# An eight-core stack of two layers: side work of the expert stage is moved between units

### Which function is being tuned?

```python
x = _layernorm(x + _L0_attn_ref(x, ...))
x = _layernorm(x + _L0_ffn_ref(x, ...))
x = _layernorm(x + _L1_attn_ref(x, ...))
x = _layernorm(x + _L1_ffn_ref(x, ...))

# experts: gates, and 16 experts of width 64 beside a shared one
_, topk_idx = jax.lax.top_k(biased, TOP_K)
topk_w = topk_w / (topk_w.sum(-1, keepdims=True) + 1e-10)
for e in range(E):
    h = _silu(xf @ w1[e].T + b1[e]) * (xf @ w3[e].T + b3[e])
    y = y + gatew[:, e:e + 1] * (h @ w2[e].T + b2[e])

# ternary weights of the last feed-forward
def _quantize(W):
    gamma = jnp.mean(jnp.abs(W))
    return jnp.clip(jnp.round(W / (gamma + EPS)), -1.0, 1.0)
```

### What was edited?

Three placements move. `SPREAD` goes from 5 to 6, so that the spreading of the roots, the normed products, the taps and the residuals of the first seven tiles come one unit later (the own residual of tile 1 goes from POOL's unit 36 to 37, behind the Newton steps that POOL has in unit 37). The magnitudes of the ternary weights go from unit 44 to 42, their sum over the partitions from 46 to 47 and the scale from 47 to 48. The 19 gate operations of the last tile begin in unit 55 and run over ten units, where they began in 58 and ran over seven. No operation is added or taken away.

```diff
-        SPREAD = 5
+        SPREAD = 6
...
-                ("turn_gates", 4, 25, SPARE), ("turn_gates", 5, 65, SPARE), ("gam", 0, 46, SPARE),
+                ("turn_gates", 4, 25, SPARE), ("turn_gates", 5, 65, SPARE), ("gam", 0, 47, SPARE),
...
-        GATES_FROM, GATES_OVER = (None, 1, 58), (None, 20, 7)
+        GATES_FROM, GATES_OVER = (None, 1, 55), (None, 20, 10)
...
-                if v in (44, 45):
-                    ternary_sums(v - 44)
+                if v == 42:
+                    ternary_sums(0)
                 if v == 45:
+                    ternary_sums(1)
                     ternary_sums(2)
-                if v == 47:
+                if v == 48:
                     ternary_scale()
```

### What does the profiler show before the change?

How to read it: one execution, slowest core, us unless ns; L and a number is a source line. 1 busy time by engine, 2 the same in 40 slices (tenths; PEclk the granted TensorE clock), 3 DMA queues, 4 the chain that set the end, 5 groups by cost and what they waited for, 6 DMA issues and landing times.

```text
span 502.2 us, 6637 instructions; the slowest of 8 cores (500.0 to 502.2 us)
## 1 busy us (share of the span) xinstructions
PE 461.5 (92%) x1952; PEld 311.8 (62%) x1952; DVE 391.5 (78%) x625; ACT 250.9 (50%) x440; POOL 325.0 (65%) x317
## 2 busy tenths in 40 slices
PE   7698899999999998999999999988989869999896
PEld 5465555656464644556777777766765547867675
DVE  2879777889888989879988697768689984877443
ACT  1544344343453534246556556444546424557996
POOL 2869998889798979306757758684746735675000
PEclk9989999999999999999999999999899998999999
DMA  8720101010100000034322142231212212220001
GB/s 216 260 75 1 43 1 43 0 44 0 42 15 28 1 1 0 0 103 142 104 89 92 57 127 98 80 93 46 83 63 65 89 42 75 79 86 0 1 1 42
DMA packets 15638, 30.45 MB, mean 61 GB/s; under 512 B 3028, under 2 KB 4452, under 8 KB 15348
## 3 DMA queue, kind: packets, MB, share of 16 engines
q1 hardware_dynamic: 15044, 29.72, 18.9%
q10 hardware_dynamic: 432, 0.28, 0.3%
q0 software_dynamic: 128, 0.04, 0.0%
HBM read 29.21 MB, written 0.82 MB: 60 GB/s over the span
## 4 chain that ended last, share of the span: by engine, by line
PE 57%; DVE 24%; issue 7%; ACT 5%; POOL 4%; DMA 1%; DVEq 0%; POOLq 0%; ACTq 0%
PE bank L1264 12%; PE bank L1449 6%; PE bank L1451 5%; PE bank L1450 5%; PE bank L1293 4%; DVE work L2024 3%; DVE work L2031 3%; PE bank L1186 3%; PE bank L1169 2%; POOL h_lo L691 2%; PE bank L1290 2%; DVE work L2129 2%; DVE work L1771 2%; PE bank L1218 1%; PE bank L1329 1%
## 5 line engine op out<-in xcount | busy, mean ns | idle before, releaser
L691 POOL TENSOR_TENSOR h_lo<-work,h_hi 128x512 fp32r<-128x512 f32 x81 | 105.8, 1309 | 94.1 <-ACT h_hi L942 83.1
L1029 ACT ACTIVATE bank<-bank,vec 128x512 f32<-128x512 f32 x72 | 47.2, 656 | 64.9 <-PE bank L1451 64.9
L1449 PE MATMUL bank<-t_hi,w_lo 128*128 128x512 f32 x162 | 70.8, 437 | 1.2 <-DVE work L2024 0.9
L942 ACT ACTIVATE h_hi<-work 128x512 fp32r<-128x512 f32 x81 | 50.8, 627 | 31.1 <-DVE work L2031 27.1
L1451 PE MATMUL bank<-t_hi,w_hi 128*128 128x512 f32 x162 | 65.2, 402 | 0.0
L1450 PE MATMUL bank<-t_lo,w_hi 128*128 128x512 f32 x162 | 64.8, 400 | 0.0
L593 POOL TENSOR_TENSOR x<-work 128x1024 f32<-128x1024 f32 x28 | 54.9, 1961 | 13.4 <-issue 12.2
L2031 DVE TENSOR_TENSOR work<-work,bank 128x512 f32<-128x512 f32 x72 | 49.5, 687 | 3.3 <-ACT bank L1029 0.9
L593 POOL TENSOR_TENSOR work<-work 128x1024 f32<-128x1024 f32 x21 | 40.6, 1948 | 10.6 <-ACT work L761 5.3
L1449 PEld LDWEIGHTS bank<-t_hi,w_lo 128*128 128x128 f32 x162 | 31.3, 193 | 13.7 <-issue 3.1
L2024 DVE SCALAR_TENSOR_TENSOR work<-bank,vec,single_b 128x512 f32<-128x512 f32 x36 | 27.0, 750 | 14.7 <-PE bank L1451 10.8
(11 more groups left out here) (340 smaller groups left out, 1050.3 us busy)
## 6 DMA issues: line engine op xcount, KB each, us to landing
single_b<-gate_rows SPq DMA_DIRECT2D x72, 128.0 KB, 3.0
prod_b<-gate_rows SPq DMA_DIRECT2D x72, 128.0 KB, 2.9
xT<-in_keys_x SPq DMA_DIRECT2D x8, 512.0 KB, 3.8
x<-in_token_x SPq DMA_DIRECT2D x1, 1792.0 KB, 10.4
x<-in_w_moe SPq DMA_DIRECT2D x1, 1728.0 KB, 14.6
x<-in_token_x SPq DMA_DIRECT2D x1, 512.0 KB, 10.2
tern_w<-in_tern_w SPq DMA_DIRECT2D x1, 512.0 KB, 3.8
out<-work SPq DMA_DIRECT2D x4, 128.0 KB, 1.7
```

Source lines behind the costliest of these rows:

```text
L691: pl.tensor_tensor(h_lo[v % DEEP][:], hid[v % DEEP], h_hi[v % DEEP][:].bitcast(F32), ALU.subtract).then_inc(s("h_lo_done"), 1)
L942: a.activation(h_hi[v % DEEP][:], hid[v % DEEP], ACT.Copy).then_inc(s("h_hi_done"), 1)
L1029: a.activation(gate_bank(v), gate_bank(v), ACT.Silu, bias=vcol("b1", u)).then_inc(s("silu_done"), 1)
L1449: mm(to, w_lo[:, blk, :], hi, start=start, stop=False)
```

### How fast was the old version?

| what | value |
|---|---|
| median of 3 runs | 505.24 us (505.02 to 554.09) |
| profiled execution, its time | 504.36 us |
| profiled span, slowest core | 502.2 us (cores 500.0 to 502.2 us) |
| PE busy | 461.5 us (92%) |
| DVE busy | 391.5 us (78%) |
| POOL busy | 325.0 us (65%) |
| ACT busy | 250.9 us (50%) |
| chain that ended last | PE 57%, DVE 24%, issue 7%, ACT 5%, POOL 4% |
| expert stage | begins at about 223 us of the span |

### Did it help?

Change in run time: +1.7%.

The changed kernel takes 513.64 us (median of four, 512.66 to 515.06) against 505.41 us for the kernel before, beside it on the same chip: a ratio of 1.0171, 95% interval 1.0151 to 1.0191. It is 8.2 us slower; 502.7 us was forecast, at most 507.0.

The account below looks back on a forecast made before the run. PE was taken as busiest overall, but DVE as setting the pace in units 41 to 64. 505.2 - 2.5 (levelling) - 1.5 (root waits) + 1.5 (tile 1's residual) = 502.7 us, with 499.0 to 507.0 us eight times in ten.

Parts of the forecast that it names:

- DVE's copy of the residual in unit 38 would wait about 5.7 us longer for POOL: Tile 1's residual on POOL, behind unit 37's Newton steps: DVE stands until about 329.9 us, some 5.7 us longer.
- PE would lose only about 1.5 us of it: PE behind DVE's stall for tile 1's residual: about two units of lead leave a loss of about 1.5 us.
- levelling DVE: Units 41 to 64: heavy units hand DVE operations to lighter ones, winning back 2 to 3 us of PE's lacking time.
- The stretch from 348 to 354 us: Stretch just before units 41 to 64: DVE has slack there, busy 3.83 of 6 us.
- 1.5 us would come from shorter waits for the roots: Before the spreading: one unit more lets Newton steps finish; of PE's 4.4 us waits in five places, 1.5 us gained.
- The way to the other side: From unit 44 on DVE paces, so its 5.7 us stall is not made up; levelling gives little: about 507 us.

### Why was the prediction wrong?

The main cause: spreading the roots one unit later costs about 7.7 of the 8.2 us. With that number alone put back (`SPREAD` 5 instead of 6) the kernel took 505.9 us, against 513.6 us changed and 505.4 us before. The largest piece of the delay that it makes is tile 1, whose residual came to stand on POOL behind twelve small Newton operations; DVE, and through it PE, then stood, and PE's clock halved behind the gap. Of the 6.7 us by which the changed kernel is late at unit 41, 5.5 us went when tile 1 alone was put back to five units. The time then fell by only 2.5 us, as units 41 to 49 took 3.0 us more. All of tile 1's steps moved in that run, so the residual's own share is read from the timeline and was not isolated.

Times of units below run from DVE's first product of one unit to that of another, as the median over the cores. Point by point:

- That DVE's copy of the residual in unit 38 would wait about 5.7 us longer for POOL: the mechanism was right and the size somewhat too large (and the times given for it, 324.0 and 329.9 us, are 5.9 us apart). It waited 5.50 us instead of 0.80, so 4.7 us longer. That PE would lose only about 1.5 us of it, having two units of lead: this is the step that failed. PE waited 3.28 us for DVE on every core, and on the slowest one the granted clock was 0.67 and 0.50 in the eight microseconds from 332 us on, a cost that the sum left out. Units 38 to 41 took 11.9 us instead of 8.9. With tile 1 alone back at five units they took 8.4 us.
- Not seen: the third tap of the convolution left the unit of the shared expert (one DVE product instead of two) for the next one, for tile 0 and tile 1. In unit 28 PE waited 1.51 us for DVE, where it had waited 0.17 us. Units 27 to 38 took 31.0 us instead of 27.3; 2.0 us of this went with tile 1 put back, 1.7 us stayed with tile 0. No run moved the tap alone.
- Not seen: DVE's step that reads the sum of the ternary magnitudes and makes the scale of it also frees a bank that PE's first down product of tile 5 waits for. A scale one unit later was put at nothing; it made PE wait 2.4 to 3.2 us, and the clock halved behind it. With the sum and the scale put back by themselves the kernel took 509.8 us, 3.8 us less.
- That levelling DVE (moving its ternary and gate operations from full units to lighter ones) gives 2 to 3 us: too large, and in part another mechanism. With the spreading and the scale both put back, units 41 to 49 took 27.1 us instead of 28.9, and 57 to 64 24.1 instead of 25.3, but 49 to 57 28.8 instead of 27.4. On the median core it brought 1.9 us by unit 79 and 1.2 us of span, and nothing in the one time, 506.24 us. Of the 1.8 us in units 41 to 49, 1.2 us are in units 46 and 47, where PE's wait for DVE's sums of the magnitudes fell from 2.2 to 1.2 us.
- The stretch from 348 to 354 us of the kernel before was read as slack of DVE just before the place of the change. It holds unit 46 and the start of unit 47, which the change touches. In and just before it PE waited 2.19 us for DVE's sums of the magnitudes, and the granted clock was 0.72. So the low share of DVE came with a stall of PE, and the change took that stall away.
- That 1.5 us would come from shorter waits for the roots: PE's waits before the spreading matmuls fell from 3.3 us in four places to 0.7 us in one, yet nothing of that was seen at the end. Counted from unit 22, unit 23 began on DVE 1.8 us earlier than before, and unit 28 1.2 us later.
- The way to the other side was named (DVE's stall isn't made up, about 507 us) but priced without the clock and without the scale. A range up to 507.0 us left no room for two losses at once.
- Not seen, and perhaps not the change's doing: 1.4 us of the slowest core's 8.9 us of span are behind the expert stage, where the clock halved for 3.4 us behind a wait of 2.07 us that both kernels have. It did so on one core of eight before and on five after.
- The losses don't add: the spreading put back is worth 7.7 us, the scale 3.8 us, of 8.2 us. With the spreading put back PE's wait for the scale was still 2.0 us, yet units 41 to 49 took 29.0 us, 28.9 before.

How much of the 8.2 us is clock alone was not isolated. An estimate from the median granted clocks: 0.984 over 501.2 us before is 2 x 0.016 x 501.2 = 16 us at half clock; 0.9705 over 509.1 us is 30 us. Half of those 14 us more, 7 us, is the most it can be. PE's busy time on the median core, for the same matmuls, rose by 5.4 us, and its idle time by 2.4 us.

### What carries over to other kernels?

Before a side step is moved by a unit, list who waits for it and also what it frees: a reader that moves past the other engine's unit turns slack into a wait. On an engine with an in-order list, look at what stands between the old place and the new one (here twelve Newton operations and a low part), not at the distance in units. And price a gap in TensorE's work at its length plus what the matmuls at half clock behind it may add: here a gap of 1.51 us cost a further 2.5 us on one core and nothing on another, and one of 2.07 us cost 1.4 us or nothing.

### What did the runs show of the hardware?

The same gap can cost the clock on one core and not on another. In the changed kernel cores 1 and 2 both waited 1.51 us for DVE in unit 28, with DVE 73.7 us past its unit 0. In the stretch behind it core 1 kept its clock:

```profile
core 1: us, PE busy (x) PEld busy (x) DVE busy (x) ACT busy (x) POOL busy (x), PEclk, DMA share, GB/s
...
300.00:304.00 4.00, 4.00 (x14) 2.46 (x15) 3.82 (x7) 2.25 (x4) 2.23 (x6) 1.00 0.26 68
```

while core 2 had 0.50 in the stretch with the same name (shown above), that is 1.2 GHz instead of 2.4 GHz. Core 1 reached unit 31 at 79.3 us, core 2 at 81.8 us: 2.5 us from the clock alone. The Trainium skill (TensorE: Matmul & The Clock Gate, What's actually happening) says that a monitor of TensorE's activity sets the clock to one of two states, half or full, and that it runs free, without regard to where the kernel's matmuls begin; by that rule, cores that run the same program can differ as these two do, and the trace agrees. Where the cores differ in this way, the slowest of eight is slower than the median: over units 0 to 79 they spread over 1.9 us before and 3.3 us after.

A small DVE copy took longer when it met one of POOL's 128x512 operations. In the kernel before, the copy of 128x128 (L2148) took 1.23 us beginning at 324.00 us, beside POOL's low part, and one of the same shape took 0.28 us six microseconds later:

```profile
323.82 1.28 POOL L691 TENSOR_TENSOR h_lo<-work,h_hi 128x512 fp32r<-128x512 f32 x1
...
330.26 0.28 DVE L2148 COPY xT<-x 128x128 f32 x1 [0.23 <-DVE work L2096]
```

The Trainium skill (SBUF — State Buffer, SBUF: two separate sides) describes an exclusive port pair for which GpSimd and some kinds of VectorE operations contend, and which the one that starts first holds for its whole instruction. The trace fits it: POOL's operation began first, and the copy ended at 325.23 us, 0.13 us behind it. So a moved step can also change its own length.
